# Edges in chained pieces of four tiles, and the block with most edges last in each layer

**Profiler page.** The page is one execution under the profiler, slowest core; times in us unless marked ns, Lnnn a source line. Parts: engine busy times, 40 slices in busy tenths (PEclk is TensorE's granted clock), DMA queues, the critical chain, the costliest instruction groups (busy, mean ns, idle before and its releaser), DMA issues.

```text
span 2562.9 us, 51515 instructions
## 1 busy us (share of the span) xinstructions
PE 2065.7 (81%) x15372; PEld 1856.3 (72%) x15372; DVE 2046.5 (80%) x5738; ACT 2023.6 (79%) x5688; POOL 1652.5 (64%) x2852
## 2 busy tenths in 40 slices
PE   5000399999999868888888899962999999999988
PEld 4000399888899867877788788951888888888776
DVE  8858488878788665999999999896778778776665
ACT  4869578888798594888887878584999999987855
POOL 4968777777777717777767566403777767755430
PEclk9999999999999788999999989785999999998969
DMA  3789778888898565466665656443566556554433
GB/s 132 256 300 403 254 242 300 292 267 291 268 303 298 189 225 182 151 195 208 188 200 186 191 181 189 134 142 129 162 181 179 173 177 177 168 163 142 141 104 104
DMA packets 262429, 523.35 MB, mean 204 GB/s; under 512 B 101244, under 2 KB 102544, under 8 KB 262148
## 3 DMA queue, kind: packets, MB, share of 16 engines
q1 hardware_dynamic: 218468, 451.39, 51.6%
q0 software_dynamic: 43680, 68.58, 11.4%
HBM read 324.98 MB, written 194.81 MB: 203 GB/s over the span
## 4 chain that ended last, share of the span: by engine, by line
PE 45%; DVE 27%; POOL 9%; ACT 6%; DMA 5%; issue 5%; SPq 2%; DVEq 0%; ACTq 0%
PE ps L1342 21%; POOL got_f_ L758 8%; DVE hot_ L996 7%; PE ps L1377 7%; PE ps L1387 6%; PE ps L1326 6%; PE ps L1358 5%; DVE stat_a_ L828 4%; DVE stat_b_ L828 4%; DMA got_f_<-table,src_of 3%; DVE rows_f_ L1072 3%; DVE y_f_ L1063 2%; DMA table<-rows_f_ 2%; DVE low_f_ L968 2%; ACT rows_f_ L1149 1%
## 5 line engine op out<-in xcount | busy, mean ns | idle before, releaser
L758 POOL DMA_INDIRECT got_f_<-table,src_of x1365 | 1443.1, 1057 | 749.7 <-issue 369.7
L1342 PE MATMUL ps<-hot_,high_f_ 128*96 128x304 f32 (+46 forms) x3750 | 1002.7, 303 | 151.8 <-DVE hot_ L996 148.8
L1342 PE MATMUL ps<-hot_,low_f_ 128*96 128x304 f32 (+46 forms) x3750 | 973.6, 298 | 0.0
L1342 PEld LDWEIGHTS ps<-hot_,high_f_ 128*96 128x96 f32 (+1 forms) x3750 | 672.7, 179 | 224.0 <-DVE low_f_ L968 111.5
L996 DVE TENSOR_SCALAR hot_<-node_at,dst_of 128x240 fp32r<-128x240 f32 (+36 forms) x1644 | 754.4, 496 | 75.3 <-PE ps L1342 69.8
L1342 PEld LDWEIGHTS ps<-hot_,low_f_ 128*96 128x96 f32 (+1 forms) x3750 | 674.5, 180 | 28.5
L1179 ACT ACTIVATE y_f_<-ps,ds 128x96 f32<-128x96 f32 x1568 | 386.8, 374 | 81.2 <-PE ps L1358 80.1
L1167 ACT COPY z_f_<-ps 97x1024 f32<-97x1024 f32 (+2 forms) x294 | 300.8, 1023 | 168.6 <-PE ps L1342 168.0
L828 DVE BATCH_NORM_STATS2 stat_a_<-y_f_ 128x6 f32<-128x192 f32 x976 | 304.5, 350 | 5.4 <-ACT y_f_ L1179 4.2
L1326 PE MATMUL ps<-ident_f,in_f_ 128*97 128x128 f32 (+1 forms) x1568 | 220.1, 287 | 99.8 <-DMA in_f_<-table 99.8
L1200 ACT ACTIVATE y_f_<-y_f_,shift_a_,rstd_a_ 128x96 f32<-128x96 f32 x784 | 293.3, 506 | 0.0
(11 more groups left out here) (120 smaller groups left out, 2459.0 us busy)
## 6 DMA issues: line engine op xcount, KB each, us to landing
x_f_<-in_x SPq DMA_DIRECT2D x146, 384.0 KB, 5.9
table<-rows_f_ SPq DMA_DIRECT2D x98, 396.0 KB
in_f_<-table SPq DMA_DIRECT2D x98, 396.0 KB
table<-rows_f_ SPq DMA_DIRECT2D x98, 392.0 KB
in_f_<-table SPq DMA_DIRECT2D x98, 392.0 KB
table<-rows_f_ SPq DMA_DIRECT2D x98, 388.0 KB
in_f_<-table SPq DMA_DIRECT2D x98, 388.0 KB
skip<-x_f_ SPq DMA_DIRECT2D x97, 384.0 KB, 4.1
```

The source lines that it names most:

```text
L758: pool.indirect_dma_start(out=got_f[g][:, u * w:(u + 1) * w], out_offset=None, in_=table[:, :], in_offset=bass.IndirectOffsetOnAxis(ap=src ...
L1342: last = pe.matmul(acc[0:w, h, :].rearrange("m (s p) -> m s p", p=P)[:, :, p0:p0 + pw], part[:, u * wide_w:u * wide_w + w], hot_view(slot, ...
```

**Old kernel.**

| | before |
|---|---|
| median time | 2566.18 us |
| profiled execution: time, span | 2564.72 us, 2562.9 us |
| granted TensorE clock, mean | 0.926 |
| PE, DVE busy | 2065.7 us (81%), 2046.5 us (80%) |
| ACT, POOL busy | 2023.6 us (79%), 1652.5 us (64%) |
| DMA | 523.35 MB, 204 GB/s |

**Computes.**

```python
h = relu(layernorm(x))
x = x + gcn(h)          # two layers: tanh(segment_sum((h @ W)[src] * norm, dst) + b), layernorm
h = relu(layernorm(x))
msg = relu(h[src] + edge_attr)
x = x + h + relu(relu((h + segment_sum(msg, dst)) @ W1 + b1) @ W2 + b2)
```

**Modification.**

`supers` become `chains` of whole blocks (seven blocks alone, then runs of about 24 tiles' edges). A chain is cut at pins, 470 expected edges apart (1,400 in a chain of one block), and each pin's rank is counted; a piece has exactly four tiles (twelve in a chain of one block) and begins at its pin, or earlier where the piece before has not reached it. The chain of block 0 is put last in the order. `dst` and `src` are first copied to one DRAM tensor, from which a piece's rows of both come in one DMA; their conversion in the first pass moves from blocks 62 and 66 to 90 and 93, the flag from 72 to 96. Two more sums enter the flag: that no start was clamped, and that `dst` is sorted.

```diff
-        supers, b = [], 0
-        while b < blocks:
-            e = b + 1
-            while e < blocks and before((e + 1) * block) - before(b * block) <= spread:
+        chains = [(b, b + 1) for b in range(heads)]
+        while chains[-1][1] < blocks:
+            b = e = chains[-1][1]
+            while e < blocks and (e == b or before(e * block) - before(b * block) < run * part):
                 e += 1
...
+            step, tiles = (far, 3 * per) if e == b + 1 else (gap, per)
+            pins = [first]
+            while True:
+                n = round(node_of(r0 + len(pins) * step) / (2 * slabs)) * 2 * slabs
+                if before(n) - r0 > count - 0.55 * step:
+                    break
+                pins.append(n)
...
+                for t in range(begin[j], begin[j + 1]):
+                    lo = min(node_of(r0 + at[k] + least(part * (t - begin[k]))) for k in range(j + 1))
+                    hi = min(node_of(r0 + at[k] + most(part * (t - begin[k]) + part - 1)) + 1 for k in range(j + 1))
...
+            c = min(left, key=lambda c: (c == 0, abs(tiles + chain_tiles[c] - (total - chain_tiles[0]) * (
+                done + chains[c][1] - chains[c][0]) / (blocks - 1)), c))
...
-            for i, (t_n, (b, _)) in enumerate(zip(plan.tiles_of, plan.supers)):
-                pool.memset(cuts[:, i:i + 1], 0.5 - b * BLOCK)
-                last = pool.memset(bound[:, i:i + 1], float(E - P * t_n))
+            for i, n in enumerate(plan.pins):
+                last = pool.memset(cuts[:, i:i + 1], 0.5 - n)
+            last.then_inc(pool_set, 1)
+            pool.memset(zero_row[:, :], 0.0)
+            for i, t_n in enumerate(plan.tiles_of):
+                off = plan.behind[i] + plan.chain_of[i] * APART
+                pool.memset(rank_of[:, i:i + 1], plan.below[i] - off)
+                pool.memset(tiles_behind[:, i:i + 1], float(off))
+                pool.memset(start_lo[:, i:i + 1], float(E - LAST_E if plan.near_end[i] else 0))
+                last = pool.memset(start_hi[:, i:i + 1], float(E if plan.near_end[i] else E - P * t_n))
...
-            for i in range(SUPERS):
+            for i, (g0, g1) in enumerate(plan.looked):
                 if i >= 2:
                     act.wait_ge(counted, i - 1)
-                act.activation(signs[i % 2][:, :], edge_rows[:, :, :].rearrange("p g e -> p (g e)"), ACT.Sign,
-                               bias=cuts[:, i:i + 1], accum_out=counts[:, i:i + 1]).then_inc(counted, 1)
+                act.activation(signs[i % 2][:, 0:(g1 - g0) * P], edge_rows[:, g0:g1, :].rearrange("p g e -> p (g e)"),
+                               ACT.Sign, bias=cuts[:, i:i + 1], accum_out=counts[:, i:i + 1]).then_inc(counted, 1)
...
-                      16: gain_w1, 20: take_w1, 62: take_rows, 66: take_edges, 72: raise_flag}
+                      16: gain_w1, 20: take_w1, 90: take_rows, 93: take_edges, 96: raise_flag}
```

More of the change, by code:

```diff
@@ L71, in __init__ @@
         blocks = -(-n_nodes // block)
-        z, spread = 4.5, 1500
+        z, heads, run, per, gap, far = 4.5, 7, 24, 4, 470.0, 1400.0
         def before(n):
@@ L86, in least, with share @@
             return ((-z + math.sqrt(z * z + 4 * max(count - 2, 0))) / 2) ** 2
-        supers, b = [], 0
-        while b < blocks:
-            e = b + 1
-            while e < blocks and before((e + 1) * block) - before(b * block) <= spread:
+        def share(rank, sign):
+            zz = 25.0
+            r = min(max(rank, 0), n_edges)
+            root = math.sqrt(max(zz * r * (1 - r / n_edges), 0.0) + zz * zz / 4)
+            return min(max((r + zz / 2 + sign * root) / (n_edges + zz), 0.0), 1.0)
@@ new lines, in __init__ @@
+        self.spans = []
+        for first in range(0, n_edges, part):
+            lo = int(n_nodes * share(first - 2, -1) ** 2) // block
+            hi = min(n_nodes - 1, math.ceil(n_nodes * share(min(first + part, n_edges) + 2, 1) ** 2)) // block
+            self.spans.append((lo, hi + 1))
+        chains = [(b, b + 1) for b in range(heads)]
+        while chains[-1][1] < blocks:
+            b = e = chains[-1][1]
+            while e < blocks and (e == b or before(e * block) - before(b * block) < run * part):
@@ L92, in __init__ @@
                 e += 1
-            supers.append((b, e))
-            b = e
-        self.supers, self.tiles_of, self.slot_of, self.bands = supers, [], [], {}
+            chains.append((b, blocks if blocks - e < 4 else e))
+        self.pins, self.tiles_of, self.slot_of, self.bands, self.behind, self.chain_of = [], [], [], {}, [], []
+        self.supers_of = []
         slot = 0
-        for i, (b, e) in enumerate(supers):
+        for c, (b, e) in enumerate(chains):
             first, stop = b * block, min(e * block, n_nodes)
[L99 to L116, removed]
@@ L117, in __init__ @@
-        self.slots = -(-slot // part) * part
-        self.order, self.at, left, tiles, done = [], [], list(range(len(supers))), 0, 0
+            r0, count = before(first), before(stop) - before(first)
+            step, tiles = (far, 3 * per) if e == b + 1 else (gap, per)
[5 more added lines that the diff above has]
+                pins.append(n)
@@ new lines, in __init__ @@
+            at = [before(n) - r0 for n in pins]
+            begin = [j * tiles for j in range(len(pins))]
+            end = max(begin[j] + math.ceil((count - at[j] + z * math.sqrt(count - at[j]) + 2) / part)
+                      for j in range(len(pins)))
+            begin.append(max(end, begin[-1] + 1))
+            pins.append(stop)
+            self.supers_of.append(list(range(len(self.pins), len(self.pins) + len(pins) - 1)))
+            for j in range(len(pins) - 1):
+                t_n = begin[j + 1] - begin[j]
+                if slot // part != (slot + t_n - 1) // part:
+                    slot = -(-slot // part) * part
+                self.pins.append(pins[j])
+                self.tiles_of.append(t_n)
+                self.slot_of.append(slot)
+                self.behind.append(begin[j] * part)
+                self.chain_of.append(c)
+                for t in range(begin[j], begin[j + 1]):
+                    lo = min(node_of(r0 + at[k] + least(part * (t - begin[k]))) for k in range(j + 1))
+                    hi = min(node_of(r0 + at[k] + most(part * (t - begin[k]) + part - 1)) + 1 for k in range(j + 1))
+                    hi = min(pins[j + 1], -(-math.ceil(hi) // (2 * slabs)) * 2 * slabs)
+                    lo = min(max(first, int(lo) // (2 * slabs) * 2 * slabs), hi - 2 * slabs)
+                    self.bands[slot + t - begin[j]] = (lo, hi)
+                slot += t_n
@@ new lines, in __init__ @@
+        self.slots = -(-slot // part) * part
+        self.near_end = []
+        for n, t_n in zip(self.pins, self.tiles_of):
+            left = n_edges - before(n)
+            self.near_end.append(left - z * math.sqrt(left) - 2 < part * t_n)
+        wide = part * part
+        self.looked, self.below = [], []
+        for n in self.pins:
+            groups = [(min(lo for lo, _ in some) * block, max(hi for _, hi in some) * block)
+                      for some in (self.spans[t:t + part] for t in range(0, len(self.spans), part))]
+            under = [g for g, (_, hi) in enumerate(groups) if hi <= n]
+            open_ = [g for g, (lo, hi) in enumerate(groups) if lo < n < hi]
+            g0, g1 = (min(open_), max(open_) + 1) if open_ else (len(under) - 1 if under else 0, len(under) if under else 1)
+            self.looked.append((g0, g1))
+            pads = len(groups) * wide - n_edges if g1 == len(groups) else 0
+            self.below.append(g0 * wide + (g1 - g0) * wide / 2 - pads)
@@ L121, in __init__ @@
+        self.order, self.at, left, tiles, done = [], [], list(range(len(chains))), 0, 0
         total = sum(self.tiles_of)
+        chain_tiles = [sum(self.tiles_of[i] for i in some) for some in self.supers_of]
         while left:
[L123 to L127, removed]
@@ L128, in __init__ @@
-            self.at += range(*supers[i])
+            c = min(left, key=lambda c: (c == 0, abs(tiles + chain_tiles[c] - (total - chain_tiles[0]) * (
+                done + chains[c][1] - chains[c][0]) / (blocks - 1)), c))
+            left.remove(c)
+            self.order += self.supers_of[c]
+            tiles, done = tiles + chain_tiles[c], done + chains[c][1] - chains[c][0]
+            self.at += range(*chains[c])
         place = {b: i for i, b in enumerate(self.at)}
-        self.first_place = [place[b] for b, _ in supers]
@@ L151, in __init__ @@
         self.quads_at = [[q for q in range(len(self.quads)) if self.first_use[q] == pos] for pos in range(blocks)]
[L154 to L164, removed]
         self.runs = []
@@ L234, in gnn_kernel @@
     plan = Plan(N, E, P, S)
-    SLOTS, SUPERS, PAIRS, QUAD_N = plan.slots, len(plan.supers), len(plan.pairs), len(plan.quads)
+    SLOTS, SUPERS, PAIRS, QUAD_N = plan.slots, len(plan.pins), len(plan.pairs), len(plan.quads)
```

(81 more changed lines are left out.)

22 lines of the change are left out of this document (11 added, 11 removed).

**Outcome.** Change in run time: -3.1%.

The changed kernel takes 2486.84 us (median of 4 runs, 2482.54 to 2492.03) against 2566.35 us: ratio 0.969, 95% interval 0.9669 to 0.971. That is 79.5 us less, where the prediction had 141 us less (2425 us; range 2355 to 2500).

The account below looks back on a forecast made before the run. One-hot work was taken to decide, on DVE and in PE's matmuls, with layer 0's gathers nearly binding. From 2566 us, 155 off the layers and 10 added for the prologue gave 2421, stated as 2425 us, 8 in 10 between 2355 and 2500.

Parts of the forecast that it names:

- narrower bands: One-hots and edge matmuls of all layers: counting every 470 edges instead of 1,450 narrows the bands, 155 us less over three layers.
- First failed step: the size of the band term: One-hot columns: some 27% go, taking 65 us a layer off PE's 359 and 65 off DVE's 251.
- of PE's 359 us a layer two thirds go by columns: Edge matmuls on PE: two thirds of their 359 us a layer scale with columns, so 65 us less.
- Second failed step: layer 0: Layer 0, PE busy 94%: 60 us less, with 436 gathers at 1.37 us, 597 us, nearly binding.
- Third failed step: the heaviest block's place: Order of blocks: moving the heaviest one gives 0, since it costs PE the same work wherever it stands.
- Fourth failed step: the first pass: Prologue: more counts on ACT, 34 us of memsets on POOL mostly hidden, edge rows taken later; 10 us charged.
- The rival of the prediction: First pass and layers: late row loads and longer tile lumps empty the gather ring; 2,590 us, slower given 0.05.

**Why the direction and the main mechanism were right and the gain came out at little more than half.**

The prediction took 155 us off the three layers (60, 50 and 45), added 10 us for the first pass (it forecast 141 us less in all), and gave the new place of the heaviest block nothing. The profiles show 36.9, 33.8 and 26.2 us off the layers, 97 in all, and 24.2 us added; by the medians the kernel takes 79.5 us less.

**The main cause is as forecast: narrower bands.** A piece that starts from a counted rank every 470 edges leaves less doubt about where its tiles lie than a super of up to 1,500 edges. Summed over the tiles by the kernels' own plans, the partitions that the one-hots of a layer span went from 34,706 to 27,298, the pairs of tile and block from 625 to 608. With the bands alone made wide again (34,750 partitions, 656 pairs) the changed kernel took 2566.6 us: the whole gain of 79.5 us is undone. What else the change does adds up to nothing, as a chain of kernels shows, each one step from the next. The kernel before with only its heaviest block taken last took 2547.6 us, 19 less. With pieces in place of supers besides, but bands as wide as before, it took 2566.6 us, 19 more: by the stages of the profiles the first pass is 24 us longer and layer 2 is 9 us longer, while layer 0, with 15 fewer tiles, is 13 us shorter and layer 1 is 1 us shorter. With the narrow bands too it took 2486.8 us, 80 less; by the stages 7, 30 and 38 us in the three layers. The wide-band kernel has 656 pairs where the kernel before has 625, so some of the 9 us and of the 80 belongs to bands that cross into more blocks and not to their width; no run separates the two.

**The time came inside the range in part by luck.** The prediction valued the move of the heaviest block at nothing; with that block back at its old place the changed kernel took 2504.1 us, outside the range of 2355 to 2500. The 17 us of the move made up for a part of what narrower bands and the first pass fell short.

**First failed step: the size of the band term.** The prediction put 27% fewer columns; it was 21.3%: one super of 1,450 edges and one piece of 470 had been taken to stand for all, while by the plans the 37 supers hold 1,351 edges in the mean and the 87 pieces 575, and the bands of block 0 hardly change. VectorE's one-hots were taken to shrink by 65 us a layer and shrank by 45 (754 to 620 us in all). The worse step was "of PE's 359 us a layer two thirds go by columns": the edge matmuls lost 33 us a layer, not 65. The rows of the kernel after show why; they are of layer 2 at full clock, grouped by shape (the number behind 128x is the columns; then the count, busy us, mean ns):

```profile
L1433 PE MATMUL ps<-hot_,low_f_ 128*96 128x160 f32 x32 | 6.7, 249 | 0.0
...
L1433 PE MATMUL ps<-hot_,low_f_ 128*96 128x64 f32 x22 | 4.5, 250 | 0.0
...
L1433 PE MATMUL ps<-hot_,low_f_ 128*96 128x376 f32 x12 | 4.1, 338 | 0.0
...
L1433 PE MATMUL ps<-hot_,low_f_ 128*96 128x320 f32 x12 | 3.6, 310 | 0.0
...
L1433 PE MATMUL ps<-hot_,low_f_ 128*96 128x304 f32 x12 | 3.5, 304 | 0.0
...
L1433 PE MATMUL ps<-hot_,low_f_ 128*96 128x200 f32 x12 | 2.7, 258 | 0.0
```

From 64 to 200 columns a matmul takes 249 to 258 ns; from 304 to 376 it goes from 304 to 338, 0.47 ns a column. The starts of edge matmuls that follow one another without idle time, in the same stretch of the kernel before, show it without the overlap: 85 ns apart at 64 to 160 columns, 97 at 208, 231 at 512 (medians). Below some 208 columns a narrower band buys next to nothing on TensorE, and 337 of the 625 pairs were that narrow before. An estimate, chosen to fit the busy times of layer 2 in the kernels before and after: 110 ns for each matmul and 1/2.4 ns for each column over 208. The plan's columns over 208 went from 41,192 to 22,440 a layer, four matmuls each, so 31 us less, and 7 for the 68 fewer matmuls; measured in layer 2, 344.9 to 307.1, 38 us less. For the kernel with wide bands, which it was not fitted to, it gives 354 us, and 350.9 were measured. By it only a fifth of the time before went by columns (69 of 344 us), where the prediction had two thirds. The Trainium skill, page TensorE: Matmul & The Clock Gate, section "Wait — 56ns, not 53.3ns?", has matmuls start columns divided by 2.4 GHz plus about 2.5 ns apart when the array is warm. An estimate from it is 29 ns at 64 columns and 216 at 512; the starts here are 85 and 231 ns apart. Above 208 columns the slope is near the page's (0.44 ns a column against 0.42), below it the measured floor decides. Each matmul here has a weight load of its own; that this makes the floor is not shown.

**Second failed step: layer 0.** Its 60 us were put down to TensorE, with gathers that "nearly bind". They bind fully: an unbroken row of 455 gathers at 1.365 us before (621 us) and 440 at 1.370 after (603 us). Of layer 0's 36.9 us, 18.7 are this row of gathers, shorter by 15, and 18.2 the gap behind it; the narrower bands alone move layer 0 by 7 us. When 91 gathers were left out of layer 0, it fell by another 38 us.

**Third failed step: the heaviest block's place, given 0.** It is worth 17 us in the changed kernel (2504.1 us with the old rule) and 19 in the kernel before (2547.6 us with that block last), all of it in layer 0. Gathers run up to 48 tiles ahead of TensorE. With light blocks last, those are ten blocks still to be done after the last gather; with block 0 last, its 44 tiles are one block. The gap from the last gather of layer 0 to the first of layer 1 was 56.1 us and became 37.9. The prediction argued only that TensorE's work on the block stays the same. In layer 1, which VectorE paces, and in layer 2 the place brings nothing, or costs up to 7 us.

**Fourth failed step: the first pass, charged 10 us, took 24.** The prediction looked at GpSimd's extra memsets and ScalarE's extra counts, and the wait of GpSimd for its first scales did shrink from 31.5 to 22.9 us instead of the start moving by them; the first scaled rows came 4 us late (67.0 against 63.1 us). The rest is the reading of offsets: SyncE reads each load's offset from SBUF into a register, alone, in the same loop that feeds and empties the first pass. With all offsets written in as numbers the changed kernel took 2433.5 us, and layer 0 began at 264.9 instead of 308.5 us; the kernel before began it at 260.4 instead of 284.3. So 87 reads cost 43.6 us and 37 cost 23.9.

The rival of the prediction, that late loads and long lumps of tiles would make the change slower at 2,590 us, had the first pass in part and was wrong on the layers. Some of the gain may have been lost to TensorE's clock, whose mean fell to 0.85 from 0.89 in layer 1 and to 0.92 from 0.94 in layer 2. With the heaviest block back at its old place it was 0.89 and 0.93, and these two layers were 10 us shorter together; but in the kernel before the same move left the clock at 0.89 and 0.94, and no run isolates the clock.

**What to carry to other kernels.**

Before a width is shortened, sort the matmuls by shape and see where their time stops falling: only columns above that point are worth taking, while the elementwise operations that build the operand gain nearly in proportion (here 18% less time for 21% less width). In a kernel whose layers start only when the whole table of the last one is stored, put last the unit of work with the most prefetched items, so that little is left after the last fetch. A register read on the engine that issues the DMAs is not small beside the DMAs themselves when it stands in the loop that paces a stage.

**What the runs showed of the hardware that was not expected.**

An offset read from SBUF by SyncE leaves 1.3 us without an issue (median 1.25 over the turns of the first pass), longer than the three issues of the turn take together (1.1 us, 0.31 to 0.44 each). With the reads left out, the first pass got shorter by 0.50 us for each of 87 reads and by 0.65 us for each of 37.

The heaviest block runs at half of TensorE's clock. Three windows near the end of layer 0 of the kernel after; in the last two the engine works on that block and is shown as busy throughout:

```profile
860.00:880.00 20.00, 17.65 (x146) 16.97 (x145) 14.64 (x49) 20.00 (x72) 15.73 (x15) 0.94 0.80 281
880.00:900.00 20.00, 20.00 (x119) 20.00 (x119) 11.09 (x37) 6.18 (x18) 15.24 (x16) 0.50 0.27 78
900.00:920.00 20.00, 20.00 (x126) 20.00 (x127) 12.20 (x41) 6.94 (x21) 8.51 (x9) 0.50 0.11 26
```

The granted clock is 0.94 and then 0.50, the lower of its two levels, 1.2 instead of 2.4 GHz, and 119 to 126 matmuls are done in 20 us instead of 146. The stretch before the fall had TensorE busy for 17.65 of 20 us. The kernel after shows 0.50 on this block in layers 1 and 2 too (1640 to 1660 and 2440 to 2460 us, busy throughout), and the kernel before where it reaches the block in layer 0 (860 to 880 us). What lowers the clock there is not shown. The same page of the Trainium skill, section "What's actually happening", has these two states of the clock and none between. The trace agrees, for its clock records hold 1.0 and 0.5 alone; values such as 0.94 are a mixture of both over the window.
